# The shared expert's activations beside the scan: turned through memory and in 32x32 blocks on VectorE instead of on TensorE

## The chip, the cores and the metric

One Trainium2 chip, one core of it. The metric is the device time of one execution of the whole program in microseconds (us), the median of several runs.

## The reference

Input is `x` of 2 x 4096 tokens of 1024 values (T = 8192). Two parts work on it.

The first is a Mamba block on all tokens: `xn = layer_norm(x)`, `z = xn @ in_proj.T` (96 channels), a convolution of width 3 along the tokens, `u = silu(conv)`, then a selective scan with 16 states per channel:

```
delta = softplus((u @ W_dt_low.T) @ W_dt.T + b) * 0.001
state[d, n] = exp(delta * A[d, n]) * state[d, n] + delta * u * B[n]     # token after token
y[d] = sum over n of state[d, n] * C[n]  +  u[d] * D[d]
h = y @ out_proj.T + x
```

The second is a mixture of experts on the same normed rows: 32 routed experts, 8 per token, and a shared expert of inner width 1024, `silu(x @ sw_gate) * (x @ sw_up) @ sw_down`. The kernel holds the shared expert as two halves of width 512 (`SH = 2`). The output is the sum of all.

Products are in f32 accuracy: each operand is split into a high part (type fp32r) and the rest, and `product` issues three matmuls, high x high, high x low, low x high.

## The kernel before

The program runs four stages, one after the other: a route stage (norm, routing, `z`, the first half of the shared expert), the scan stage (the scan and the second half of the shared expert), a plan stage, and the expert stage (the routed experts). The change is in the scan stage alone.

**How the scan stage is tiled.** Tokens go in 16 chunks of 512 (`C`), a chunk in 4 tiles of 128 (`J`, `P`). The 96 channels x 16 states make 12 groups of 128 partitions (`NG`), so a chunk of the scan is 12 steps q = 0..11, each a scan along 512 tokens. While chunk s is scanned, the shared expert works on the four tiles of chunk s - 1: tile `t = 4 (s - 1) + k` beside steps q = 3k, 3k + 1, 3k + 2. The first chunk has no tile beside it; after the last chunk four tiles are left without a scan.

**The order of the work** is written out by hand. Each engine has one list of calls in program order, and semaphores tie the lists together.

- TensorE, `ffn_tile` (from line 1283): `gate(t)` (24 matmuls into `pg`), a `collect` of the scan (2 matmuls, the sum over states of an earlier step), `up(t)` (24 matmuls into `pu`), a `collect`, `down_tile(t - 1)` (30 matmuls: 24 for the shared expert's down product, 6 for the Mamba block's output projection, half by half into the buffers `pg` and `pu`), a `collect`, `turn_activated(t)`: four transposes of `sg` into the PSUM tile `ta` (line 1266). `down_tile(t - 1)` waits for `al_ready`, that is for `a_low(t - 1)`, and half by half for `gated(t)` and `activated(t)`, which free `pg` and `pu`.
- ScalarE, `chunk` (from 1147): at q = 3k `gated(t)`, the silu of `pg` into `sg` (1139); in every step `spread`, a load of 512 KB that repeats rows of step sizes and inputs over the states into `rep` (1107, two buffers in turn), `decay`, the exponential `dA` of the next step (1118), `hc_high`, the high part of the step's result; at q = 3k + 2 `a_high(t)`, the high part of the turned activations (1135).
- VectorE, `chunk` (from 1429): at q = 3k + 1 `activated(t)`, which multiplies `pu` into `sg` (1413) and waits for `up(t)`; in every step `advance`, which makes `dBu` (1372), runs the scan (1377) and keeps the last state (1380); some instructions of the next chunk's convolution and softplus; `hc_low` (1387); `summed`, which adds the down product to the output rows (1422, q = 3k + 1 and 3k + 2); at q = 3k + 2 `a_low(t)` (1408).
- GpSimd multiplies each step's scan by `C` and loads the shared expert's inputs; SyncE loads and stores the output rows (`sums`).

`spread` for step q + 2 waits until `dA` and `dBu` of step q, which share its buffer, are made.

The expert stage has the other way of turning activations already: they are stored to a small DRAM tensor, loaded with 4 neighbouring rows side by side, and turned in 32x32 blocks by one VectorE instruction (lines 1826, 1832, 1931); rows of the down weights are arranged to fit.

Of the kernel before, what the change touches and what calls it, by code (L numbers as in the profile page):

```python
# [803 lines left out]
def scan_stage(nc, T, B, io):  # L804
# [4 lines left out]

    (xs_d, z_d, dd_d, out, table, convw, convb, xpT, xpB, xpC, dtT, dtb, alog, dpar, opT, w_all, slots, payload) = io  # L810
    NC = T // C
# [4 lines left out]
    with ExitStack() as ctx:  # L816
# [20 lines left out]
        a_hi = sb("ta_hi", [P, KI, P], F32R)  # L837
        a_lo = sb("ta_lo", [P, KI, P], F32R)
        sums = sb("sums", [P, 2, H])
        bs = [sums[:, q] for q in range(2)]  # L840
        ident = sb("tident", [P, P])

# [24 lines left out]
        dA = ring("dA", [P, C])  # L867
        dBu = ring("dBu", [P, C])
        hs = ring("hs", [P, C])
# [10 lines left out]
        pd = (pg, pu)  # L880
        ta = pb("tta", [P, KI, P])
        yp = [pb(f"yp{i}", [P, C]) for i in range(2)]
# [17 lines left out]
        av_ready = sem("av_ready")  # L900
        ta_done = sem("ta_done")
        ah_ready = sem("ah_ready")
        al_ready = sem("al_ready")
        down_done = sem("down_done")
# [26 lines left out]
        def known(c, n):  # L931
            return isinstance(c, int) and c == n

        def last_of(s):


            return known(s, NC - 1)
# [17 lines left out]
        @block.sync  # L955
        def _(sp):
            def load_z(s, r):
                sp.dma_start(zs[r][:], z_d[:, bass.ds((s + 1) * (C + 2), C + 2)]).then_inc(z_loaded[r], 16)

            def load_sum(t, q):  # L960
                sp.dma_start(bs[q], out[bass.ds(t * P, P)]).then_inc(bs_loaded[q], 16)

            def store_sum(t, q):
                sp.wait_ge(sum_ready, t * 2 + 2)
                sp.dma_start(out[bass.ds(t * P, P)], bs[q]).then_inc(out_stored[q], 16)

            for dst, src in ((cw, convw), (cb, convb), (w_dt, xpT), (w_B, xpB), (w_C, xpC), (w_dtp, dtT),
                             (b_dt, dtb), (a_log, alog), (dp, dpar)):
                sp.dma_start(dst[:], src).then_inc(loaded, 16)
            sp.dma_start(w_o, opT).then_inc(loaded, 16)  # L970
            for s in range(2):
                load_z(s, s)
            sp.wait_ge(wo_ready, 2)
            for n in range(2 * NCH):
                if n >= 2:
                    sp.wait_ge(split_lo, n - 1)
                sp.dma_start(bs[n % 2], w_all[(E + 1) * NCH + n // 2][:, n % 2 * H:n % 2 * H + H])\
                    .then_inc(staged[n % 2], 16)
            for t in range(2):
                sp.wait_ge(split_lo, 2 * NCH - 1 + t)  # L980
                load_sum(t, t)

            def tile(m, k):


                t = m * J + k
                q = k % 2
                first = known(m, 0) and k == 0
                final = known(m, NC - 1)
                if not first:  # L990
                    store_sum(t - 1, 1 - q)
                    if not (final and k == 3):
                        sp.wait_ge(out_stored[1 - q], m * 32 + (k + 1) // 2 * 16)
                        load_sum(t + 1, 1 - q)

            def chunk(s, r):
                if not (known(s, NC - 1) or known(s, NC - 2)):
                    sp.wait_ge(conv_ready, s + 1)
                    load_z(s + 2, r)
                if not known(s, 0):  # L1000
                    for k in range(J):
                        tile(s - 1, k)

            chunks(sp, chunk, ((2, NC - 2),))
            for k in range(J):
                tile(NC - 1, k)
            store_sum(NT - 1, 1)
            for q in range(2):
                sp.wait_ge(out_stored[q], 16 * (NT // 2))

        @block.gpsimd
        def _(pool):
            g = nc.gpsimd
            g.memset(ident[:], 0.0)
            g.memset(gather_f, 1.0).then_inc(consts, 1)
            pool.wait_ge(consts, 1)
            g.affine_select(out=ident[:], in_=ident[:], compare_op=ALU.not_equal, fill=1.0, base=0,
                            pattern=[[-1, P]], channel_multiplier=1)
            g.affine_select(out=gather_f, in_=gather_f, compare_op=ALU.is_ge, fill=0.0, base=0,
# [44 lines left out]
        def _(act):  # L1064
# [33 lines left out]
            def spread(s, r, q):  # L1098
# [5 lines left out]
                if not (known(s, 0) and q < 2):  # L1104
                    act.wait_ge(dA_ready, n - 1)
                    act.wait_ge(dBu_ready, n - 1)
                a.dma_start(rep[q % 2][:].rearrange("p a c -> p (a c)"), bass.AP(
# [12 lines left out]
            def y_high(s, r):  # L1120
                act.wait_ge(y_ready, s * 3 + 1)
                if not (known(s, 0) or known(s, 1)):
                    act.wait_ge(down_done, s * 8 - 8)
                a.activation(y_hi[r][:], yT[:], ACT.Copy).then_inc(y_ready, 1)

            def hc_high(s, q):
# [4 lines left out]
                a.activation(hc_hi[q % 2][:], hc[:], ACT.Copy).then_inc(hh_ready, 1)  # L1131

            def a_high(t):
                act.wait_ge(ta_done, t + 1)
                a.activation(a_hi[:], ta[:], ACT.Copy).then_inc(ah_ready, 1)

# [10 lines left out]
            def chunk(s, r):  # L1147
                for q in range(NG):
                    t = s * J + (q // 3 - J)
                    if q % 3 == 0 and not known(s, 0):  # L1150
                        gated(t)
                    if q + 2 < NG:
                        spread(s, r, q + 2)
# [20 lines left out]
                    if known(s, 0):  # L1174
                        weights_high(q)
                    if q % 3 == 2 and not known(s, 0):
                        a_high(t)

# [14 lines left out]
            for k in range(J):  # L1193
                gated(NT - J + k)
                if k == 0:
                    y_high(NC - 1, 1)
                a_high(NT - J + k)

        @block.tensor
        def _(pe):  # L1200
# [59 lines left out]

            def turn_activated(t):
                pe.wait_ge(av_ready, t + 1)
                if not known(t, 0):
                    pe.wait_ge(al_ready, t)
                for i in range(KI):
                    last = nc.tensor.transpose(ta[:, i], sg[:, i * P:(i + 1) * P], ident[:])
                last.then_inc(ta_done, 1)

            def down_tile(t, chunk_done, j, r, end=False):

                pe.wait_ge(al_ready, t + 1)
                pe.wait_ge(y_ready, chunk_done * 3)
# [8 lines left out]
            def ffn_tile(mth, k, r, between):  # L1283
# [12 lines left out]
                between(2)  # L1296
                turn_activated(t)

# [20 lines left out]
        def _(dve):  # L1319
# [45 lines left out]
            def advance(s, r, q):  # L1365
# [4 lines left out]
                if q == 0:  # L1370
                    dve.wait_ge(rows_ready, s * 3 + 3)
                v.tensor_tensor(dBu[q % 2][:], rep[q % 2][:, 1], Bs[r][:], ALU.mult).then_inc(dBu_ready, 1)
                dve.wait_ge(dBu_ready, n + 1)
                dve.wait_ge(dA_ready, n + 1)
                if not (known(s, 0) and q < 2):
                    dve.wait_ge(hc_ready, n - 1)
                v.tensor_tensor_scan(hs[q % 2][:], dA[q % 2][:], dBu[q % 2][:], state[:, q:q + 1], ALU.mult,
                                     ALU.add).then_inc(scan_done, 1)
# [17 lines left out]
            def y_low(s, r):  # L1396
                dve.wait_ge(y_ready, s * 3 + 2)
                v.tensor_tensor(y_lo[r][:], yT[:], y_hi[r][:], ALU.subtract).then_inc(y_ready, 1)

            def weights_low(q):  # L1400
# [3 lines left out]
                    .then_inc(split_lo, 1)  # L1404

            def a_low(t):
                dve.wait_ge(ah_ready, t + 1)
                v.tensor_tensor(a_lo[:], ta[:], a_hi[:], ALU.subtract).then_inc(al_ready, 1)

# [19 lines left out]
            def chunk(s, r):  # L1429
                for q in range(NG):  # L1430
# [20 lines left out]
                    if q == 1 and not known(s, 0):  # L1451
                        tail(s - 1, 1 - r)
                    hc_low(s, q)
                    if q == 1 and not known(s, 0):
                        y_low(s - 1, 1 - r)
# [4 lines left out]
                    if q % 3 == 2 and begun:  # L1460
                        summed(t - 1, (k - 1) % J, 1)
                    if q % 3 == 2 and ffn:
                        a_low(t)

# [8 lines left out]
            for k in range(J):  # L1473
                t = NT - J + k
                if k == 0:
                    y_low(NC - 1, 1)
                activated(t)
                for h in range(2):
                    summed(t - 1, (k - 1) % J, h)
                a_low(t)  # L1480
            for h in range(2):
# [532 lines left out]
def build(nc, A, T, B):  # L2014
# [9 lines left out]
    with ExitStack() as ctx:  # L2024
# [4 lines left out]
        with ExitStack() as part:  # L2029
# [3 lines left out]
                                   A["rbias"], A["w_all"], cnt_base, slots, payload))  # L2033
            scan_stage(nc, T, B, (xs_d, z_d, dd_d, A["out"], table, A["convw"], A["convb"], A["xpT"], A["xpB"],
                                  A["xpC"], A["dtT"], A["dtb"], A["alog"], A["dpar"], A["opT"], A["w_all"], slots,
# [7 lines left out]
def layouts(x, ln_w, ln_b, in_proj_W, conv_w, conv_b, x_proj_W, dt_proj_W, dt_proj_b, A_log, D_param, out_proj_W,  # L2043
# [15 lines left out]
    def terms(w):  # L2059


        return w.reshape(E, 4, KI, P // 4, H).transpose(0, 2, 1, 3, 4).reshape(E, I, H)

    down = np.concatenate([terms(w_down), sw_down.reshape(SH, I, H)])
    n = E + SH
# [32 lines left out]
```

## Time and profile before

| | |
|---|---|
| median of 3 runs | 11729.98 us (11729.92 to 11731.9) |
| the profiled execution's own time | 11792.17 us |
| its span | 11790.5 us, mean granted TensorE clock 0.983 |
| TensorE matmul | 11326.4 us busy (96%) |
| TensorE weight load | 9288.4 us (79%) |
| VectorE | 4600.6 us (39%) |
| ScalarE | 2987.6 us (25%) |
| GpSimd | 4274.9 us (36%) |
| chain that ended last | TensorE 66%, VectorE 2%, issue 2%, DMA 2%, ScalarE 1% |

Durations come from the one profiled execution, the time from separate runs. A matmul's busy time overlaps that of the next, since they are pipelined: a matmul of 512 columns is shown with 0.39 us while the next begins 0.23 us after it. A share of the whole span mixes stages with different limits; the scan stage lies between about 1440 and 2950 us of the span, the expert stage after it.

### The profile page before, as it was taken

Reading aid. Unit: us, or ns where it says so; the run is one execution under the profiler, and the core shown is the slowest. Engines: PE = TensorE matmul, PEld = TensorE weight load, DVE = VectorE, ACT = ScalarE, POOL = GpSimd, SP = SyncE. Lnnn points to the kernel's source line nnn. Section 1 sums busy time; section 2 is a strip of 40 time slices with the busy share of each in tenths; the row PEclk is TensorE's granted clock in tenths of the full one; section 3 lists DMA queues with packets and bytes.
Section 4 is the critical chain, followed back from the end, with each engine's and each line's share of the span. In section 5 each row is a group of like instructions: output and inputs, shape, how many; then the busy total and the mean of one; then the engine's idle time right before and its main releaser. Section 6 shows DMA issues by size and latency. Waiting matters only on the chain.

```text
span 11790.5 us, 200734 instructions
## 1 busy us (share of the span) xinstructions
PE 11326.4 (96%) x50496; PEld 9288.4 (79%) x50497; DVE 4600.6 (39%) x6239; ACT 2987.6 (25%) x4098; POOL 4274.9 (36%) x4236
## 2 busy tenths in 40 slices
PE   8999779998999999999999999999999999999998
PEld 7877557776888888888888878878887787888887
DVE  5666566664323323333323233232334323223222
ACT  2111144442222222222222222222223222222221
POOL 2555442221333333333333333333333333333333
PEclk9999889999999999999999999999999999999999
DMA  4333266765444444444544454454555545444443
GB/s 157 127 130 125 93 172 175 181 178 151 101 107 106 117 96 117 117 121 113 138 96 117 96 148 104 97 134 96 138 130 169 138 97 152 97 96 117 97 96 84
DMA packets 918209, 1451.51 MB, mean 123 GB/s; under 512 B 314531, under 2 KB 585059, under 8 KB 895049
## 3 DMA queue, kind: packets, MB, share of 16 engines
q0 software_dynamic: 212800, 623.06, 24.7%
q10 hardware_dynamic: 384512, 383.85, 11.6%
q1 hardware_dynamic: 320776, 443.28, 11.4%
q8 instruction: 40, 0.66, 0.0%
q14 instruction: 81, 0.66, 0.0%
HBM read 853.67 MB, written 596.15 MB: 123 GB/s over the span
## 4 chain that ended last, share of the span: by engine, by line
PE 66%; DVE 2%; issue 2%; DMA 2%; ACT 1%; DVEq 1%; ACTq 0%; POOL 0%; SPq 0%; POOLq 0%
PE pd L66 7%; PE pd L68 7%; PE pd L67 7%; PE pg L66 7%; PE pg L68 7%; PE pg L67 7%; PE pu L68 7%; PE pu L67 7%; PE pu L66 7%; DMA activated<-av 1%; DVE w_lo L1908 1%; DMA aq<-activated 1%; ACT w_hi L1817 1%; DVEq L1589 0%; DVE aT L1931 0%
## 5 line engine op out<-in xcount | busy, mean ns | idle before, releaser
L1772 POOL DMA_INDIRECT xq<-xn_rows,idx_q x2124 | 2187.0, 1030 | 936.6 <-issue 486.9
L1780 POOL DMA_INDIRECT out_rows<-y,idx_s x528 | 864.3, 1637 | 4510.0 <-issue 4499.4
L1956 DVE SCALAR_TENSOR_TENSOR av<-pu,scale,sg 128x512 f32<-128x512 f32 x528 | 396.3, 751 | 3610.0 <-PE pu L68 3397.4
L66 PE MATMUL pd<-w_hi,a_hi 128*128 128x512 f32 x4224 | 1661.7, 393 | 122.1 <-DVE a_lo L1935 89.6
L66 PE MATMUL pg<-w_hi,x_hi 128*128 128x512 f32 x4224 | 1645.3, 390 | 47.3 <-DVE x_lo L1924 39.4
L67 PE MATMUL pd<-w_lo,a_hi 128*128 128x512 f32 x4224 | 1654.1, 392 | 0.0
L68 PE MATMUL pd<-w_hi,a_lo 128*128 128x512 f32 x4224 | 1653.6, 391 | 0.0
L66 PE MATMUL pu<-w_hi,x_hi 128*128 128x512 f32 x4224 | 1644.8, 389 | 4.9 <-DVEq L1973 4.8
L67 PE MATMUL pg<-w_lo,x_hi 128*128 128x512 f32 x4224 | 1644.6, 389 | 0.0
L68 PE MATMUL pg<-w_hi,x_lo 128*128 128x512 f32 x4224 | 1644.4, 389 | 0.0
L67 PE MATMUL pu<-w_lo,x_hi 128*128 128x512 f32 x4224 | 1643.6, 389 | 0.0
L68 PE MATMUL pu<-w_hi,x_lo 128*128 128x512 f32 x4224 | 1643.5, 389 | 0.0
L1821 ACT ACTIVATE x_hi<-xT 128x1024 fp32r<-128x1024 f32 x530 | 562.8, 1062 | 3885.6 <-DVE xT L1920 3817.6
L66 PEld LDWEIGHTS pd<-w_hi,a_hi 128*128 128x128 f32 x4224 | 799.7, 189 | 309.9 <-issue 141.2
L66 PEld LDWEIGHTS pg<-w_hi,x_hi 128*128 128x128 f32 x4224 | 793.8, 188 | 213.4 <-DVE x_lo L1924 39.9
L68 PEld LDWEIGHTS pd<-w_hi,a_lo 128*128 128x128 f32 x4224 | 799.2, 189 | 167.7
L67 PEld LDWEIGHTS pd<-w_lo,a_hi 128*128 128x128 f32 x4224 | 800.1, 189 | 165.4
L66 PEld LDWEIGHTS pu<-w_hi,x_hi 128*128 128x128 f32 x4224 | 793.0, 188 | 173.9 <-DVEq L1973 9.7
L67 PEld LDWEIGHTS pg<-w_lo,x_hi 128*128 128x128 f32 x4224 | 793.8, 188 | 164.7
L68 PEld LDWEIGHTS pg<-w_hi,x_lo 128*128 128x128 f32 x4224 | 793.7, 188 | 164.8
L68 PEld LDWEIGHTS pu<-w_hi,x_lo 128*128 128x128 f32 x4224 | 793.0, 188 | 164.5
L67 PEld LDWEIGHTS pu<-w_lo,x_hi 128*128 128x128 f32 x4224 | 793.0, 188 | 164.2
(286 smaller groups left out, 14552.6 us busy)
## 6 DMA issues: line engine op xcount, KB each, us to landing
stage<-in_w_all SPq DMA_DIRECT2D x174, 1024.0 KB, 15.1
activated<-av ACTq DMA_DIRECT2D x528, 256.0 KB
aq<-activated ACTq DMA_DIRECT2D x528, 256.0 KB
rep<-steps ACTq DMA_DIRECT2D x192, 512.0 KB
xq<-xn_rows,idx_q POOLq DMA_INDIRECT x2124
xt<-in_x SPq DMA_DIRECT2D x64, 512.0 KB
xn_rows<-xn SPq DMA_DIRECT2D x64, 512.0 KB, 2.6
xn_turned<-sx_hi SPq DMA_DIRECT2D x64, 512.0 KB
```

The lines of the kernel that those rows point to most:

```text
L66: m(dst, hi, whi[:, cols], start=begin, stop=False)
L67: m(dst, hi, wlo[:, cols], start=False, stop=False)
L68: return m(dst, lo, whi[:, cols], start=False, stop=end)
L1772: g.indirect_dma_start(out=xq[q][:, n], out_offset=None, in_=xn_q, in_offset=bass.IndirectOffsetOnAxis(ap=idx_q[q][:, n:n + 1], axis=0))\
L1780: g.indirect_dma_start(out=out, out_offset=bass.IndirectOffsetOnAxis(ap=idx_s[q][:, 0:1], axis=0), in_=y[q][:], in_offset=None, compute_op ...
L1817: a.activation(w_hi[q][:], stage[q][:], ACT.Copy).then_inc(split_hi[q // 2], 1)
L1821: a.activation(x_hi[q][:].rearrange("p b (g j) -> p b g j", g=4), xT[:].rearrange("p (g b j) -> p b g j", g=4, b=KH), ACT.Copy).then_inc(x ...
L1908: return v.tensor_tensor(w_lo[q][:], stage[q][:], w_hi[q][:], ALU.subtract)\
L1956: v.scalar_tensor_tensor(out=av[:], in0=pu[:], scalar=scale[q][:].bitcast(F32), in1=sg[:], op0=ALU.mult, op1=ALU.mult).then_inc(av_ready, 1)
```

## The change

In the scan stage, the four transposes on TensorE, their identity matrix and their PSUM tile go. In their place ScalarE's queue stores `sg` to the DRAM tensor `activated` (at q = 3k + 2) and loads it into `aq` with four rows side by side (at the next q = 3k); VectorE turns `aq` into `aT` (end of q = 3k); `a_high` and `a_low` of tile t - 1 move into step q = 3k + 1 of tile t. The three semaphores of these steps become one, `a_parts`, which counts them. Since a turned tile then holds its tokens in another order, `y` is split in that order (`by_rows`, `in_rows`), the output rows are loaded and stored in it (`rows`), and the second half's down weights are arranged before the launch (`terms`).

Besides, `dBu` has no buffer of its own any more: the multiply writes back into `rep`, and `spread` waits for the scan of the step whose buffer it takes.

```diff
@@ load and store of the output rows, SyncE
+            def rows(t):
+                return out[bass.ds(t * P, P)].rearrange("(j g) h -> g j h", g=4)
-                sp.dma_start(bs[q], out[bass.ds(t * P, P)]).then_inc(bs_loaded[q], 16)
+                sp.dma_start(bs[q], rows(t)).then_inc(bs_loaded[q], 16)
@@ ScalarE
                 if not (known(s, 0) and q < 2):
-                    act.wait_ge(dA_ready, n - 1)
-                    act.wait_ge(dBu_ready, n - 1)
+                    act.wait_ge(scan_done, n - 1)
...
-                a.activation(y_hi[r][:], yT[:], ACT.Copy).then_inc(y_ready, 1)
+                a.activation(by_rows(y_hi[r]), in_rows(yT), ACT.Copy).then_inc(y_ready, 1)
...
+            def store_activated(t):
+                act.wait_ge(av_ready, t + 1)
+                a.dma_start(a_d.rearrange("a p c -> p a c"), sg[:].rearrange("p (a c) -> p a c", a=4))\
+                    .then_inc(a_stored, 16)
+            def load_activated(t):
+                act.wait_ge(a_stored, t * 16 + 16)
+                if not known(t, 0):
+                    act.wait_ge(a_parts, t * 3 - 2)
+                a.dma_start(aq[:], a_d.rearrange("a (j g) c -> (a j) (g c)", g=4)).then_inc(a_loaded, 16)
             def a_high(t):
-                act.wait_ge(ta_done, t + 1)
-                a.activation(a_hi[:], ta[:], ACT.Copy).then_inc(ah_ready, 1)
+                act.wait_ge(a_parts, t * 3 + 1)
+                if not known(t, 0):
+                    act.wait_ge(down_done, t * 2)
+                a.activation(a_hi[:].rearrange("p b (g j) -> p b g j", g=4),
+                             aT[:].rearrange("p (g b j) -> p b g j", g=4, b=KI), ACT.Copy).then_inc(a_parts, 1)
@@ ScalarE, chunk
+                    if q % 3 == 0 and begun:
+                        load_activated(t - 1)
-                    if q % 3 == 0 and not known(s, 0):
+                    if q % 3 == 0 and ffn:
                         gated(t)
+                    if q % 3 == 1 and begun:
+                        a_high(t - 1)
+                    if q % 3 == 2 and ffn:
+                        store_activated(t)
                     if q + 2 < NG:
                         spread(s, r, q + 2)
...
-                    if q % 3 == 2 and not known(s, 0):
-                        a_high(t)
@@ TensorE
-            def turn_activated(t):
-                pe.wait_ge(av_ready, t + 1)
-                if not known(t, 0):
-                    pe.wait_ge(al_ready, t)
-                for i in range(KI):
-                    last = nc.tensor.transpose(ta[:, i], sg[:, i * P:(i + 1) * P], ident[:])
-                last.then_inc(ta_done, 1)
             def down_tile(t, chunk_done, j, r, end=False):
-                pe.wait_ge(al_ready, t + 1)
+                pe.wait_ge(a_parts, t * 3 + 3)
...
-                turn_activated(t)
@@ VectorE
-                v.tensor_tensor(dBu[q % 2][:], rep[q % 2][:, 1], Bs[r][:], ALU.mult).then_inc(dBu_ready, 1)
+                v.tensor_tensor(rep[q % 2][:, 1], rep[q % 2][:, 1], Bs[r][:], ALU.mult).then_inc(dBu_ready, 1)
...
-                v.tensor_tensor(y_lo[r][:], yT[:], y_hi[r][:], ALU.subtract).then_inc(y_ready, 1)
+                v.tensor_tensor(by_rows(y_lo[r]), in_rows(yT), by_rows(y_hi[r]), ALU.subtract).then_inc(y_ready, 1)
...
+            def turn_activated(t):
+                dve.wait_ge(a_loaded, t * 16 + 16)
+                if not known(t, 0):
+                    dve.wait_ge(a_parts, t * 3)
+                v.transpose(aT[:], aq[:]).then_inc(a_parts, 1)
             def a_low(t):
-                dve.wait_ge(ah_ready, t + 1)
-                v.tensor_tensor(a_lo[:], ta[:], a_hi[:], ALU.subtract).then_inc(al_ready, 1)
+                dve.wait_ge(a_parts, t * 3 + 2)
+                v.tensor_tensor(a_lo[:].rearrange("p b (g j) -> p b g j", g=4),
+                                aT[:].rearrange("p (g b j) -> p b g j", g=4, b=KI),
+                                a_hi[:].rearrange("p b (g j) -> p b g j", g=4), ALU.subtract).then_inc(a_parts, 1)
@@ VectorE, chunk
                     hc_low(s, q)
+                    if q % 3 == 1 and begun:
+                        a_low(t - 1)
...
                         summed(t - 1, (k - 1) % J, 1)
-                    if q % 3 == 2 and ffn:
-                        a_low(t)
+                    if q % 3 == 0 and begun:
+                        turn_activated(t - 1)
@@ ScalarE and VectorE, the four tiles after the last chunk
                 t = NT - J + k
+                load_activated(t - 1)
                 gated(t)
...
+                a_high(t - 1)
+                store_activated(t)
...
+                turn_activated(t - 1)
...
+                a_low(t - 1)
                 activated(t)
```

`begun` is false only for the very first tile, which has no tile before it.

## Rows read from the trace of the kernel before

**Rows 1.** Windows view: us; busy us (instructions) by engine; granted clock; DMA share; GB/s.
```profile
1466.00:1565.00 99.00, 34.59 (x83) 17.32 (x84) 75.00 (x92) 42.86 (x57) 35.06 (x23) 0.57 0.67 171
1565.00:2820.00 1255.00, 1224.65 (x5274) 955.21 (x5275) 805.88 (x1175) 555.89 (x742) 343.19 (x339) 0.99 0.69 178
2820.00:2903.00 83.00, 81.59 (x368) 66.99 (x367) 18.25 (x27) 9.06 (x14) 4.68 (x8) 1.00 0.28 95
```

**Rows 2.** Timeline, TensorE, one tile: start us, duration us, then the instruction.
```profile
2123.14 0.40 PE L1228 MATMUL yp<-hc_hi,gather 128*96 128x512 f32 x1
...
2123.61 0.39 PE L66 MATMUL tpg<-tw_hi,ta_hi 128*128 128x512 f32 x1
...
2130.52 0.40 PE L1228 MATMUL yp<-hc_hi,gather 128*96 128x512 f32 x1
...
2130.98 0.60 PE L1266 MATMUL tta<-tident,tsg 128*128 128x128 f32 x4
2131.34 0.48 PE L66 MATMUL tpg<-tw_hi,tx_hi 128*128 128x512 f32 x1
```

**Rows 3.** Timeline, VectorE, the same tile; in brackets idle time before, and releaser.
```profile
2123.41 0.69 DVE L1413 TENSOR_TENSOR tsg<-tpu,tsg 128x512 f32<-128x512 f32 x1 [0.44 <-PE tpu L68]
2124.68 0.69 DVE L1372 TENSOR_TENSOR dBu<-rep,Bs 128x512 f32<-128x512 f32 x1 [0.58 <-DMA rep<-steps]
2125.49 1.28 DVE L1377 TENSOR_TENSOR_SCAN hs<-dA,state,dBu 128x512 f32<-128x512 f32 x1
...
2129.04 0.69 DVE L1387 TENSOR_TENSOR hc_lo<-hc,hc_hi 128x512 fp32r<-128x512 f32 x1
2129.65 0.68 DVE L1422 TENSOR_TENSOR sums<-tpg,sums 128x512 f32<-128x512 f32 x1
```

**Rows 4.** Timeline, TensorE and VectorE, the chunk's other tiles: `down` starts, `hc_low`.
```profile
2080.08 0.39 PE L66 MATMUL tpg<-tw_hi,ta_hi 128*128 128x512 f32 x1
...
2102.05 0.50 PE L66 MATMUL tpg<-tw_hi,ta_hi 128*128 128x512 f32 x1
...
2143.26 0.39 PE L66 MATMUL tpg<-tw_hi,ta_hi 128*128 128x512 f32 x1
...
2084.18 0.68 DVE L1387 TENSOR_TENSOR hc_lo<-hc,hc_hi 128x512 fp32r<-128x512 f32 x1
...
2105.16 0.68 DVE L1387 TENSOR_TENSOR hc_lo<-hc,hc_hi 128x512 fp32r<-128x512 f32 x1
...
2148.00 0.69 DVE L1387 TENSOR_TENSOR hc_lo<-hc,hc_hi 128x512 fp32r<-128x512 f32 x1
```

**Rows 5.** Timeline, TensorE, around idle times before `down` or at it.
```profile
1646.51 0.47 PE L1228 MATMUL yp<-hc_hi,gather 128*96 128x512 f32 x1 [2.76 <-DVE hc_lo L1387]
1646.81 0.39 PE L1229 MATMUL yp<-hc_lo,gather 128*96 128x512 f32 x1
...
1734.28 0.63 PE L67 MATMUL tpg<-tw_lo,ta_hi 128*128 128x512 f32 x1
...
1821.43 0.74 PE L1228 MATMUL yp<-hc_hi,gather 128*96 128x512 f32 x1 [4.01 <-DVE hc_lo L1387]
...
1822.39 0.63 PE L66 MATMUL tpg<-tw_hi,ta_hi 128*128 128x512 f32 x1
...
1826.23 0.44 PE L66 MATMUL tpg<-tw_hi,ta_hi 128*128 128x512 f32 x1
```

**Rows 6.** Tile view of `tta`: duration ns min/median/max, first and last start.
```profile
L1266 PE MATMUL tta<-tident,tsg x256: 270/272/421, 1565.8 to 2901.1; 128*128 128x128 f32 x128
```

**Rows 7.** Tile views of `activated` and `aq`, the expert stage; columns as in rows 6.
```profile
L1826 ACTq DMA_DIRECT2D activated<-av x528: 377/381/402, 2963.0 to 11734.7; - x176
L1832 ACTq DMA_DIRECT2D aq<-activated x528: 326/332/356, 2966.7 to 11737.0; - x176
L1931 DVE STREAM_TRANSPOSE aT<-aq x528: 711/711/718, 2973.9 to 11741.1; 128x512 f32<-128x512 f32 x176
```

More of the change, by code:

```diff
@@ L804, in scan_stage @@
 def scan_stage(nc, T, B, io):
-    (xs_d, z_d, dd_d, out, table, convw, convb, xpT, xpB, xpC, dtT, dtb, alog, dpar, opT, w_all, slots, payload) = io
+    (xs_d, z_d, dd_d, a_d, out, table, convw, convb, xpT, xpB, xpC, dtT, dtb, alog, dpar, opT, w_all, slots,
+     payload) = io
     NC = T // C
@@ L838, in scan_stage @@
         a_lo = sb("ta_lo", [P, KI, P], F32R)
+        aq = sb("taq", [P, I])
+        aT = sb("taT", [P, I])
         sums = sb("sums", [P, 2, H])
         bs = [sums[:, q] for q in range(2)]
-        ident = sb("tident", [P, P])
         cw = sb("cw", [D, 3])
@@ L867, in scan_stage @@
         dA = ring("dA", [P, C])
-        dBu = ring("dBu", [P, C])
         hs = ring("hs", [P, C])
@@ L880, in scan_stage @@
         pd = (pg, pu)
-        ta = pb("tta", [P, KI, P])
         yp = [pb(f"yp{i}", [P, C]) for i in range(2)]
@@ L900, in scan_stage @@
         av_ready = sem("av_ready")
-        ta_done = sem("ta_done")
-        ah_ready = sem("ah_ready")
-        al_ready = sem("al_ready")
+        a_stored = sem("a_stored")
+        a_loaded = sem("a_loaded")
+        a_parts = sem("a_parts")
         down_done = sem("down_done")
@@ L932, in known, with by_rows, in_rows @@
             return isinstance(c, int) and c == n
+        def by_rows(y):
+            return y[:].rearrange("d (t g j) -> d t g j", t=J, g=4)
+        def in_rows(y):
+            return y[:].rearrange("d (t j g) -> d t g j", t=J, g=4)
         def last_of(s):
@@ L958, in load_z @@
                 sp.dma_start(zs[r][:], z_d[:, bass.ds((s + 1) * (C + 2), C + 2)]).then_inc(z_loaded[r], 16)
+            def rows(t):
+                return out[bass.ds(t * P, P)].rearrange("(j g) h -> g j h", g=4)
             def load_sum(t, q):
-                sp.dma_start(bs[q], out[bass.ds(t * P, P)]).then_inc(bs_loaded[q], 16)
+                sp.dma_start(bs[q], rows(t)).then_inc(bs_loaded[q], 16)
             def store_sum(t, q):
                 sp.wait_ge(sum_ready, t * 2 + 2)
-                sp.dma_start(out[bass.ds(t * P, P)], bs[q]).then_inc(out_stored[q], 16)
+                sp.dma_start(rows(t), bs[q]).then_inc(out_stored[q], 16)
             for dst, src in ((cw, convw), (cb, convb), (w_dt, xpT), (w_B, xpB), (w_C, xpC), (w_dtp, dtT),
@@ L1013, in _ @@
             g = nc.gpsimd
-            g.memset(ident[:], 0.0)
             g.memset(gather_f, 1.0).then_inc(consts, 1)
             pool.wait_ge(consts, 1)
-            g.affine_select(out=ident[:], in_=ident[:], compare_op=ALU.not_equal, fill=1.0, base=0,
-                            pattern=[[-1, P]], channel_multiplier=1)
             g.affine_select(out=gather_f, in_=gather_f, compare_op=ALU.is_ge, fill=0.0, base=0,
@@ L1149, in chunk @@
                     t = s * J + (q // 3 - J)
-                    if q % 3 == 0 and not known(s, 0):
+                    ffn = not known(s, 0)
+                    begun = ffn and not (known(s, 1) and q < 3)
+                    if q % 3 == 0 and begun:
+                        load_activated(t - 1)
+                    if q % 3 == 0 and ffn:
                         gated(t)
+                    if q % 3 == 1 and begun:
+                        a_high(t - 1)
+                    if q % 3 == 2 and ffn:
+                        store_activated(t)
                     if q + 2 < NG:
@@ L1193, in _ @@
             for k in range(J):
-                gated(NT - J + k)
+                t = NT - J + k
+                load_activated(t - 1)
+                gated(t)
                 if k == 0:
                     y_high(NC - 1, 1)
-                a_high(NT - J + k)
+                a_high(t - 1)
+                store_activated(t)
+            load_activated(NT - 1)
+            a_high(NT - 1)
         @block.tensor
@@ L1376, in advance @@
                     dve.wait_ge(hc_ready, n - 1)
-                v.tensor_tensor_scan(hs[q % 2][:], dA[q % 2][:], dBu[q % 2][:], state[:, q:q + 1], ALU.mult,
+                v.tensor_tensor_scan(hs[q % 2][:], dA[q % 2][:], rep[q % 2][:, 1], state[:, q:q + 1], ALU.mult,
                                      ALU.add).then_inc(scan_done, 1)
@@ L1479, in _ @@
                     summed(t - 1, (k - 1) % J, h)
-                a_low(t)
+            turn_activated(NT - 1)
+            a_low(NT - 1)
             for h in range(2):
@@ L2033, in build @@
                                    A["rbias"], A["w_all"], cnt_base, slots, payload))
-            scan_stage(nc, T, B, (xs_d, z_d, dd_d, A["out"], table, A["convw"], A["convb"], A["xpT"], A["xpB"],
+            scan_stage(nc, T, B, (xs_d, z_d, dd_d, a_d, A["out"], table, A["convw"], A["convb"], A["xpT"], A["xpB"],
                                   A["xpC"], A["dtT"], A["dtb"], A["alog"], A["dpar"], A["opT"], A["w_all"], slots,
@@ L2059, in terms @@
     def terms(w):
-        return w.reshape(E, 4, KI, P // 4, H).transpose(0, 2, 1, 3, 4).reshape(E, I, H)
-    down = np.concatenate([terms(w_down), sw_down.reshape(SH, I, H)])
+        return w.reshape(-1, 4, KI, P // 4, H).transpose(0, 2, 1, 3, 4).reshape(-1, I, H)
+    first, second = sw_down.reshape(SH, 1, I, H)
+    down = np.concatenate([terms(w_down), first, terms(second)])
     n = E + SH
```

## The prediction

> **What bounds the kernel now.** I read the view by stretches first, then the order of single instructions. In the 1255 us in which the scan runs beside the shared expert, TensorE is busy 1224.65 us at a granted clock of 0.99; VectorE 805.88, ScalarE 555.89, the DMA engines 0.69 of the time [rows 1]. TensorE sets the pace there and stands idle 30 us in all. So a microsecond that the change puts on TensorE, or during which it makes TensorE wait, is a microsecond of the kernel; work on the other engines is free until TensorE waits for it. The route stage before and the routed experts after are not edited.
>
> Next, one tile on TensorE [rows 2]: after the `up` product comes one `collect` (2123.14), and the `down` product of the tile before follows at once (2123.61). It can, because its split operands were finished a whole product earlier: the transposes of tile t stand at the end of tile t's work (2130.98), and `a_low` has the whole of the next `gate` and `up` to follow. Then VectorE in that tile [rows 3]: once `up` ends it runs `activated` (2123.41), the multiply and the scan of the next step (2124.68, 2125.49), three softplus instructions, `hc_low` (2129.04). All of this lies beside `down`, which needs none of it to start, only `activated` for its second half.
>
> **The change part by part.**
>
> *The new place of `a_low`.* This is the largest term. `down_tile(t - 1)` on TensorE still follows `up(t)`, but it now waits for `a_low(t - 1)`, and VectorE issues that behind `activated(t)`, the next `advance` and `hc_low`. `activated(t)` itself waits for `up(t)`. VectorE works its list in order, so nothing of the chain can run before `up` ends, and TensorE has just two `collect` matmuls to fill the time; then `down`, the next `gate` and everything else on TensorE stand queued behind the wait.
>
> The size comes from the order in the present trace. VectorE's instructions in a row start 0.60 us apart (2129.04 to 2129.65) [rows 3] and a subtraction of this shape takes 0.69 us, so `a_low` would end about 1.3 us after `hc_low` starts. For the four tiles of one chunk, `hc_low` start plus 1.34 us (0.60, 0.69 and 0.05 to TensorE) less the present start of `down` [rows 2 to 4]: 2129.04 + 1.34 - 2123.61 = 6.77; 2084.18 + 1.34 - 2080.08 = 5.44; 2105.16 + 1.34 - 2102.05 = 4.45; 2148.00 + 1.34 - 2143.26 = 6.08. Mean 5.7 us. Part of it is VectorE waiting for the load of `rep` (0.58 us before the multiply at 2124.68 [rows 3]), which a longer tile gives more time; I take 5.5. Tiles affected: `down` of tiles 0 to 58, the ones with a scan beside the next tile: 59. 59 x 5.5 = 324 us. Ends: 59 x 4.45 = 263 and 59 x 6.77 = 399.
>
> *The clock after each gap.* The present trace has gaps at this very place. After one of 4.01 us (1821.43) matmuls went from 0.39 to 0.63 us and came back at 1826.23; after one of 2.76 us (1646.51) they did not slow; at 1734.28 they slowed in a stretch with a shorter gap [rows 5]. That is the lower of the two levels, 1.2 against 2.4 GHz. The 11 matmuls from 1821.43 to 1826.23 took 4.80 us; at the 0.23 us spacing of 2123.14 to 2123.61 [rows 2] (two matmuls in 0.47 us) they take 2.53, so a fall costs 2.3 us. The new gaps are 4.4 to 6.8 us. I take 1.7 us for each, below 2.3 because the smallest of them are near 4.01: 59 x 1.7 = 100 us; ends 0 and 59 x 2.3 = 136. The Trainium skill (TensorE: Matmul & The Clock Gate, HAM oscillation) says that a loop whose bursts of matmuls are parted by waits has its clock throttled again in every round; by that rule this term would be near its upper end and rival B below would go, while the rows show falls after only some gaps.
>
> *The transposes leave TensorE.* Four per tile, 256 in all [rows 6]. In one tile they start at 2130.98 and the next `gate` at 2131.34 [rows 2]: 0.36 us. 64 x 0.36 = 23 us gained, all of it on the path.
>
> *The turn on VectorE.* A 128x512 turn takes 0.711 us in the expert stage, which already works in this way [rows 7]. It is put at the end of the step before `up` ends; in the tile of rows 3 VectorE stood idle 0.44 us before `activated`, and the multiply behind it waited 0.58 us for its load, so 0.7 us is nearly covered: nothing, and up to 0.3 us a tile if the load comes early, which the ends above hold. The Trainium skill (VectorE: DVE Perf Modes, Rules for kernel authors) gives a 128x128 transpose to TensorE where PSUM will do as the destination, which speaks against the edit. By the rows the engine hardly matters: 0.36 against 0.711 us, the latter on an engine with room; with that rule the sum would be the same.
>
> *Store and load of the activations.* Two transfers of 256 KB a tile on ScalarE's queue. From the issue of the store to the turn the expert stage shows 2973.9 - 2963.0 = 10.9 us for its first tile and 11741.1 - 11734.7 = 6.4 us for its last [rows 7]. From `activated(t)` to the next tile's turn there is at least the `down` of 6.9 us (2123.61 to 2130.52, 30 matmuls of 0.23) [rows 2] and the next `gate` of 24 x 0.23 = 5.5 us, plus the new gap. So they are hidden under the scan, at nothing; their cover gone, they cost as in rival C. At the end of the stage only the last `down` covers: 6.4 to 10.9 us against 6.9, plus 0.711 - 0.36; I put 3 us, ends 0 and 5.
>
> *`rep` freed after the scan instead of before it, `dBu` in place.* The load of the step after next starts one scan (1.28 us [rows 3]) later. Beside the shared expert the load that matters is issued behind `gated` anyway: nothing. In the scan's first chunk, 99 us with no shared expert beside it and VectorE busy 75.00 [rows 1], it can add 12 x 1.28 = 15 us at most; most of these steps are VectorE's, so 3, ends 0 and 15.
>
> *The rest.* Rows of `out` in another order are the same 4 KB rows; the weight rows are arranged before the launch; the strided y splits (once a chunk) stand behind `a_low` while VectorE would wait for `down`. Nothing.
>
> Sum: 324 + 100 - 23 + 3 + 3 = 407 us. Against its own profiled execution (11792.2 us) that is 12,199; that execution is 62 us above the median of the runs, in stages that the change leaves alone, so I add to the median: 11,730 + 407 = 12,137.
>
> **The rivals.** A, the forecast: 12,137 us. For it: the order of VectorE's list, and a gap like it that cost clock.
>
> B, the gaps come but the clock mostly holds, since the bursts between them are long (5.5 + 5.5 + 6.9 us of products): 11,730 + 324 - 17 = 12,037. For it: the gap of 2.76 us without a fall. Against: the new ones are all longer than 4.01.
>
> C, the transfers get in the way. The loads of `rep` run on the same queue as the new store and load, with the DMA engines busy 0.69 already [rows 1]. If each tile's critical load came behind one of 256 KB and lost 4 us (the round trip of 10.9 less 6.9 us), the scan, `hc_low` and `a_low` move with it: 59 x 4 = 236 more, 12,373. Against: at that moment the new transfers have long been issued, and a longer tile thins the traffic.
>
> D, on the other side: faster. Its place is the wait of `down`; it decides when `a_low(t - 1)` ends before the `collect` after `up(t)`. Then there are no gaps, the 23 us of the transposes are gained and the present 30 us of idle time might shrink: 11,707, at best 11,677. It would need VectorE to run `a_low` ahead of `activated`; the diff puts it three calls behind.
>
> E, the change doesn't pace anything because another wait stood there already: within 20 us of before. The rows show `down` right behind `collect`, so hardly.
>
> **How the numbers follow.** Chances: A 0.73, B 0.14, C 0.09, D 0.02, E 0.02. A's own ends: 263 + 59 - 23 = 299 (half the falls at 2 us) and 399 + 136 - 23 + 20 = 532, so 12,029 to 12,262; the range takes in B a little below: 11,985 to 12,265. What a measurement of this kernel can tell from no change is about 0.2%, 23 us. Faster by more 0.02, within it 0.02, slower 0.96.
>
> **What would show it.** Right: in the view of waits, TensorE waiting for `ta_lo` before `down` some 59 times, 4 to 7 us each, together near 320; the stretch from the first gate of the shared expert to the end of the scan about 1255 + 400 us; matmuls of 0.63 us at the head of most `down` products and a mean clock clearly under 0.99; 64 turns of 0.71 us on VectorE, no transposes on TensorE. Wrong: `down` still following `collect` at once (D), gaps without slow matmuls (B), VectorE's long waits being on `rep` or `aq` loads (C), or a gap well under 4 us, which would mean that the chain behind `activated` is shorter than read here.

## The result and the profile after

The changed kernel takes 12,342.9 us (median of 5; 12,321.3 to 12,354.0) against 11,730.0: ratio 1.0519, 95% interval 1.0508 to 1.053. It is slower by 613 us where 407 were forecast, outside the range. The direction and the chain of waits were as forecast; one edit that was costed at nothing costs 204 us, and the experiments below show which.

First the windows view of the changed kernel, for the stretch that answers to the second line of [rows 1] (us; busy us by engine; granted clock; DMA share; GB/s).

```profile
1510.00:3380.00 1870.00, 1351.55 (x5156) 1036.83 (x5157) 852.42 (x1253) 579.73 (x752) 370.42 (x346) 0.84 0.54 138
```

About the same work fills 1870 us instead of 1255. TensorE's busy time rose by 127 us only, which is mostly slower matmuls (clock 0.84 instead of 0.99); the rest is idle time. The DMA engines are busy 0.54 of the time instead of 0.69, so the transfers became thinner on the whole, and yet one of them comes later, as the lines below show. That will matter.

The view of waits, TensorE, from the first tile to the end of the stage (who waited for whom: us in total, times, longest):

```profile
PE tpg L66 <- DVE ta_lo L1438: 443.6, 56, 14.0
PE yp L1261 <- DVE hc_lo L1411: 70.0, 17, 11.2
...
PE tpg L66 <- ACT y_hi L1132: 33.2, 6, 9.3
```

`down` waits 62 times; the six waits put down to `y_hi` stand at the same place, in the first tile of a chunk, where `a_low` ends at about the same time. Now the third tile of a chunk, as in [rows 2, 3]. Timelines of TensorE and then VectorE in the changed kernel:

```profile
2186.65 0.39 PE L1262 MATMUL yp<-hc_lo,gather 128*96 128x512 f32 x1
2197.69 0.79 PE L66 MATMUL tpg<-tw_hi,ta_hi 128*128 128x512 f32 x1 [10.65 <-DVE ta_lo L1438]
2198.28 0.63 PE L67 MATMUL tpg<-tw_lo,ta_hi 128*128 128x512 f32 x1
...
2201.66 0.40 PE L66 MATMUL tpg<-tw_hi,ta_hi 128*128 128x512 f32 x1
```

```profile
2186.74 0.65 DVE L1445 TENSOR_TENSOR tsg<-tpu,tsg 128x512 f32<-128x512 f32 x1
2191.91 0.69 DVE L1396 TENSOR_TENSOR rep<-rep,Bs 128x512 f32<-128x512 f32 x1 [4.52 <-DMA rep<-steps]
2192.72 1.28 DVE L1401 TENSOR_TENSOR_SCAN hs<-dA,state,rep 128x512 f32<-128x512 f32 x1
...
2196.27 0.69 DVE L1411 TENSOR_TENSOR hc_lo<-hc,hc_hi 128x512 fp32r<-128x512 f32 x1
2196.87 0.69 DVE L1438 TENSOR_TENSOR ta_lo<-taT,ta_hi 128x512 fp32r<-128x512 f32 x1
```

The chain is the forecast one, instruction by instruction: `activated`, multiply, scan, `hc_low`, `a_low`, then `down`, its first matmuls at 0.63 us. What was not forecast is the 4.52 us in it: the load of `rep`, 0.58 us late in [rows 3], is now late by 4.5. The issues in the queues of ScalarE (`rep`) and SyncE (output rows), changed kernel:

```profile
2179.89 0.60 ACTq L1115 DMA_DIRECT2D rep<-steps  x1
```

```profile
2177.00 0.59 SPq L977 DMA_DIRECT2D out_rows<-sums  x1
2189.98 0.57 SPq L973 DMA_DIRECT2D sums<-out_rows  x1
```

and the same places in the kernel before:

```profile
2116.67 0.59 ACTq L1107 DMA_DIRECT2D rep<-steps  x1
```

```profile
2113.80 0.36 SPq L965 DMA_DIRECT2D out_rows<-sums  x1
2116.57 0.33 SPq L961 DMA_DIRECT2D sums<-out_rows  x1
```

`rep` takes 12.0 us from issue to landing (2179.89 to 2191.91) instead of 8.0 (2116.67 to 2124.68 in [rows 3]). SyncE issues its load as soon as the store before it has landed: that takes 13.0 us now (9 to 13 over the stage, 12.2 in the median) and took 2.8 (2.6 to 9.1 over the stage, about 3 in the median). The bytes are the same.

**The balance.** Counted over the timeline from the first `gate` of the stage to the last, which are 1928.5 us apart instead of 1337.6, 591 more: idle time before TensorE's instructions 525.6 against 35.4 us, 490 more; matmuls of the shared expert's products and the output projection that are shown with over 0.55 us 620 against 48, at 0.43 instead of 0.23 us apart, 114 more; the transposes 23 less. Together 581. Behind the last `gate`, the last `down` waits 14.0 us (1.4 before) and the expert stage's first `gate` 47.2 (39.5 before): another 20.

### The profile page after: what moved, and what is told of

The parts are those of the page before. It is cut to its first block, busy times and chain, and to the rows that moved or that the text cites. A ratio compares the mean times of both kernels' runs of the same rounds, so it can differ in the third digit from the quotient of the medians.

```text
span 12344.4 us, 200595 instructions
## 1 busy us (share of the span) xinstructions
PE 11407.6 (92%) x50240; PEld 9344.1 (76%) x50241; DVE 4647.7 (38%) x6303; ACT 3006.3 (24%) x4098; POOL 4302.5 (35%) x4234
## 4 chain that ended last, share of the span: by engine, by line
PE 61%; DVE 3%; issue 2%; DMA 2%; ACT 1%; ACTq 1%; DVEq 1%; SPq 0%; POOL 0%; POOLq 0%
PE pd L66 7%; PE pd L68 7%; PE pd L67 7%; PE pg L66 7%; PE pg L68 7%; PE pg L67 7%; PE pu L68 7%; PE pu L67 7%; PE pu L66 7%; DVE w_lo L1945 2%; DMA activated<-av 1%; ACT w_hi L1854 1%; DMA aq<-activated 1%; ACTq L1626 0%; DVE aT L1968 0%
## 5 line engine op out<-in xcount | busy, mean ns | idle before, releaser
L66 PE MATMUL pg<-w_hi,x_hi 128*128 128x512 f32 x4224 | 1645.7, 390 | 54.7 <-DVE x_lo L1961 47.2
```

The lines of the kernel that those rows point to most:

```text
L66: m(dst, hi, whi[:, cols], start=begin, stop=False)
```

## The experiments

Theory 1: the loss has two parts, the new place of `a_low`, and the row order of the output, whose one transfer per tile is slow and makes `rep` late. Rivals: the new store and load of 256 KB make `rep` late; or `rep` does because it is freed a scan later. Times are medians; each ratio is to the kernel before on the same chip, with its 95% interval.

**Plain row order.**

```diff
-                return out[bass.ds(t * P, P)].rearrange("(j g) h -> g j h", g=4)
+                return out[bass.ds(t * P, P)]
```

> The changed kernel with one edit undone: the output rows are loaded and stored in their plain order (so the rows of the shared expert's part land in another order than the reference's; the work is the same). Theory 1 (the row order slows these two transfers, they share engines with the loads of rep, and rep then lands 3 to 4 us late in steps 8 and 11 and at the chunk's start): the gaps before down fall from 10.2 to about 6.8 us in the third tile of a chunk and from 9.6 to about 6.1 in the fourth, some 150 us in all, 12,150 to 12,200 us; store to next load on SyncE's queue falls from about 12 to 3 to 7 us. Rival (the new 256 KB store and load on ScalarE's queue make rep late): no change, 12,320 to 12,350. Rival (rep is freed a scan later): no change either.

Measured: 12,139.1 us, ratio 1.035 (1.0333 to 1.0367). Its waits of TensorE, and two issues of SyncE, those that answer to the ones above:

```profile
PE tpg L66 <- DVE ta_lo L1438: 288.0, 54, 8.9
...
PE tpg L66 <- ACT y_hi L1132: 31.5, 6, 5.3
PE yp L1261 <- DVE hc_lo L1411: 30.0, 17, 4.1
```

```profile
2224.63 0.35 SPq L977 DMA_DIRECT2D out_rows<-sums  x1
2227.40 0.33 SPq L973 DMA_DIRECT2D sums<-out_rows  x1
```

And VectorE in the third tile that follows this store:

```profile
2234.38 0.65 DVE L1445 TENSOR_TENSOR tsg<-tpu,tsg 128x512 f32<-128x512 f32 x1
2234.95 0.86 DVE L1396 TENSOR_TENSOR rep<-rep,Bs 128x512 f32<-128x512 f32 x1
```

One line takes back 204 us; SyncE's next load follows its store in 2.8 us again, the multiply no longer waits for `rep`, and in the median the gap of the third tile is 6.5 us instead of 10.2, of the fourth 6.5 instead of 9.6. Both rivals, which expected no change, fall as the cause of the late `rep`.

**The same rows in four transfers.**

```diff
-                sp.dma_start(bs[q], rows(t)).then_inc(bs_loaded[q], 16)
+                for g in range(4):
+                    sp.dma_start(sums[g * 32:g * 32 + 32, q], rows(t, g)).then_inc(bs_loaded[q], 16)
```

(the store likewise; `rows` takes the group's number; the counts of the waits times four)

> The changed kernel with the row order kept, but each block of output rows moved by four transfers of 32 rows instead of one whose outermost dimension is 4. Theory 1a (the shape of the one transfer spreads it badly, an outermost dimension of 4): as with plain rows, 12,150 to 12,200 us. Theory 1b (rows 16 KB apart in memory are slow in themselves): no gain, 12,300 or more.

Measured: 12,157.6 us, 1.0368 (1.0351 to 1.0386). The rows lie just as scattered as in the changed kernel, and 185 of the 204 us come back: it is the shape of the one transfer.

**16 groups and 2 groups.** In `rows`, `g=16` and `g=2`:

> The changed kernel with rows taken in 16 groups of 8 instead of 4 groups of 32, in one transfer (another row order than the reference's, the same work; rows lie 64 KB apart). If the outermost dimension of the transfer sets how many of the 16 engines share it: store to next load about as with plain rows, 12,130 to 12,180 us. If it is the scattered rows: 12,300 or more.

> The changed kernel with rows taken in 2 groups of 64 instead of 4 of 32, in one transfer (another row order than the reference's, the same work). If the outermost dimension sets the share of the engines: store to next load about twice the 12 us of four groups, and slower than the changed kernel, 12,500 us or more. If scattering alone costs, fewer jumps, not slower than 12,343.

Measured: 12,185.2 us, 1.0388 (1.037 to 1.0405), with 16 groups; 12,687.3 us, 1.081 (1.0788 to 1.0832), with 2 (two executions only). SyncE's queue, 16 groups and then 2:

```profile
2188.30 0.60 SPq L977 DMA_DIRECT2D out_rows<-sums  x1
2192.35 0.57 SPq L973 DMA_DIRECT2D sums<-out_rows  x1
```

```profile
2175.05 0.54 SPq L973 DMA_DIRECT2D sums<-out_rows  x1
2175.79 0.76 SPq L977 DMA_DIRECT2D out_rows<-sums  x1
2216.95 0.54 SPq L973 DMA_DIRECT2D sums<-out_rows  x1
```

Store to next load: 2.8 us in plain order, 4.0 with 16 groups, 12.2 in the median with 4, 41 here with 2 (17 to 42 over the stage, 35 in the median; the other buffer's load, issued at 2175.05, may still be in flight ahead of the store, so this is not the time of one transfer). The time of the kernel rises as the outermost dimension falls, though the rows lie furthest apart with 16. With 2 groups the output rows themselves come late as well:

```profile
PE tpg L66 <- DVE sums L1454: 333.8, 53, 12.0
```

The Trainium skill (DMA: Bandwidth & Descriptors, Why a DMA increments its semaphore by 16 and not by 1) says why: a transfer is spread over the largest number of engines, up to 16, that divides the outermost dimension of both sides. By that rule 4 groups leave the transfer to 4 of the 16 engines, and a transfer that is spread over more of them, like `rep`, ends when its share on the crowded ones ends. These runs agree with it, and so do the packets counted on SyncE's queue (packets, MB, share): plain order, 16 groups, 4 groups (the changed kernel), 2 groups, and four transfers of 32 rows.

```profile
q1 hardware_dynamic: 320776, 443.28, 10.8%
q1 hardware_dynamic: 320776, 443.28, 11.5%
q1 hardware_dynamic: 319240, 443.27, 11.0%
q1 hardware_dynamic: 318984, 443.27, 10.5%
q1 hardware_dynamic: 326920, 443.30, 11.4%
```

The bytes are the same to 0.03 MB. The 64 tiles have 128 loads and stores of output rows. With 16 groups no packet is missing, with 4 groups 1,536 are, 12 a transfer, with 2 groups 1,792, 14 a transfer; four transfers in place of one bring 6,144 more, 16 for each of the 384 transfers added. That is what comes out if every transfer ends in one small packet for each engine that carries it, and the engines are 16, 16, 4 and 2. No view here shows the single engines, and that the load of `rep` is held up on the crowded ones is inferred from this.

**The row order alone, in the kernel before** (`rows` as in the change, nothing else):

> The kernel before with one edit added: output rows loaded and stored in the changed kernel's order, by one transfer whose outermost dimension is 4 (the rows then land in another order than the reference's; the work is the same). Theory: the transfer alone makes rep late and the scan's chain paces the tile even where a_low is early, 11,900 to 12,150 us, with waits of collect for hc_low. Rival (the slow transfer only hurts by lengthening the new wait of down): at the time of before within 40 us.

Measured: 12,014.7 us, 1.0244 (1.0227 to 1.0262): 285 us by this edit alone. The waits:

```profile
PE yp L1231 <- DVE hc_lo L1390: 208.6, 56, 10.9
```

Here `a_low` is early, so `collect` meets the late scan instead of `down`. Theory 1 holds, and the rival that the slow transfer only lengthens the new wait falls.

**`a_low` ahead of `activated`**, alone and then with the rows in four transfers:

```diff
+                    if q % 3 == 1 and begun:
+                        a_low(t - 1)
                     if q % 3 == 1 and ffn:
                         activated(t)
...
                     hc_low(s, q)
-                    if q % 3 == 1 and begun:
-                        a_low(t - 1)
```

> The changed kernel with one call moved: a_low(t - 1) ahead of activated(t) in VectorE's list, everything else as changed. The theory of the prediction (down waits because a_low stands behind activated, the multiply, the scan and hc_low): the waits of down for ta_lo fall from 444 us to under 100, the slow matmuls at the head of down mostly go, 11,800 to 11,950 us, the rest being collects that wait for hc_low since rep still lands late. Rival (the late rep and with it the scan's own chain set the pace of a tile): only the part up to the scan's pace is won, 12,050 or more, with the waits moved to collect.

> Both edits: rows in four transfers and a_low ahead of activated. If the new place of a_low and the late rep are the whole of the loss: 11,700 to 11,780 us, at the kernel before or 20 us under it for the transposes that left TensorE. If something else in the change costs (store and load of the activations, rep freed after the scan, the turn on VectorE): 11,850 or more.

Measured: 12,191.6 us, 1.0391 (1.0374 to 1.0408), alone; 11,847.7, 1.0097 (1.008 to 1.0114), with both. Waits of the first, then of the second:

```profile
PE yp L1261 <- DVE hc_lo L1411: 313.1, 66, 12.3
PE tpg L66 <- DVE ta_lo L1438: 72.9, 44, 14.0
```

```profile
PE yp L1263 <- DVE hc_lo L1413: 85.7, 24, 10.5
PE tpg L66 <- DVE ta_lo L1440: 51.8, 46, 2.8
```

My expectation for the first, 11,800 to 11,950, was wrong and the rival right: the wait for `ta_lo` went, and with `rep` still late most of it came back as waits for `hc_low`. Moving the call wins 151 us while the transfer is slow and 310 once it isn't (12,157.6 to 11,847.7). So both causes hide each other in part. The second kernel (`e4` from here on) keeps 118 us that neither theory names: some 50 of them stand in the waits for `ta_lo` above, and some 50 in the waits for `hc_low` in the first tiles of the chunks (81 us against 31 before).

**`rep` freed after the scan, `dBu` in place, in the kernel before:**

```diff
-                    act.wait_ge(dA_ready, n - 1)
-                    act.wait_ge(dBu_ready, n - 1)
+                    act.wait_ge(scan_done, n - 1)
```

(and the multiply writes into `rep`, from which the scan reads)

> The kernel before with one edit added: dBu written back into rep, and the load of rep waiting for the scan instead of for dA and dBu. Prediction's step: 0 to 15 us, only in the first chunk. Rival (the later load costs a part of what the changed kernel loses beside the shared expert, where the kernel with both other edits undone is still 118 us slower): 11,780 to 11,850 us.

Measured: 11,728.5 us, 0.9998 (0.9988 to 1.0007). It costs nothing there.

**What is left: three orders of the turn.** All have the rows in four transfers. The first has store and load on SyncE's queue, the turn and `a_low` at the head of step 3k and `a_high` ahead of `gated`; the second has `e4`'s order with store and load on SyncE's queue; the third is the second with a quarter of the bytes of the new transfers (its edit below is against the second).

> The turn as in the changed kernel, with rows in four transfers, and the store and load of the activations on SyncE's queue, the turn and a_low at the head of step 3k in VectorE's list, a_high ahead of gated in ScalarE's. If what is left in the kernel with both edits (118 us) is ScalarE standing in load_activated for a store that lands behind the loads of rep: 11,700 to 11,760 us, no gap of more than 3 us before a collect at the chunk's start, and down behind collect without a wait. If it is the traffic of the new transfers or the later load of rep: 11,800 or more, with the same gaps at the chunk's start.

> The kernel with both edits (rows in four transfers, a_low ahead of activated), and the store and load of the activations issued from SyncE instead of ScalarE, so that ScalarE no longer stands in front of gated until the store has landed; turn, a_high and a_low where they were. If that stand is most of the 118 us left: 11,730 to 11,780 us. If it is that the two new transfers share the DMA engines with rep, whoever issues them: 11,820 to 11,880, with gaps before the collect at the chunk's start as before.

> The same, with a quarter of each store and load moved (one of four column blocks; the rest of aq is zero, so the result of the shared expert's second half is wrong in three quarters of its inner width; every wait and instruction stays). If the traffic of the two transfers is what is left: 60 us or more under the kernel with whole transfers. If it is the order on the queues: the same within 20 us.

```diff
-                sp.dma_start(a_d.rearrange("a p c -> p a c"), sg[:].rearrange("p (a c) -> p a c", a=4))\
-                    .then_inc(a_stored, 16)
+                sp.dma_start(a_d[0], sg[:, 0:P]).then_inc(a_stored, 16)
...
-                sp.dma_start(aq[:], a_d.rearrange("a (j g) c -> (a j) (g c)", g=4)).then_inc(a_loaded, 16)
+                sp.dma_start(aq[0:32], a_d[0].rearrange("(j g) c -> j (g c)", g=4)).then_inc(a_loaded, 16)
```

Measured: 11,884.5 us, 1.0128 (1.0112 to 1.0145); 11,864.6, 1.0107 (1.009 to 1.0124); 11,857.5, 1.0104 (1.0087 to 1.0121). Neither of the first two gains anything on the 11,847.7 of `e4`, so the expectation that most of the 118 us is ScalarE standing ahead of `gated` until the store has landed found no support. The quarter moves the time by 7 us, inside the intervals: in this order of the calls the traffic of the new transfers is not it. The second brought a cost of its own. Groups of ScalarE's table loads ahead of the silu, here and in `e4` (busy us, mean ns | idle before, releaser):

```profile
L1161 ACT ACT_TABLE_LOAD x41 | 52.6, 1283 | 227.1 <-PE tpg L68 186.6 <-issue 40.5
```

```profile
L1163 ACT ACT_TABLE_LOAD x42 | 53.9, 1283 | 52.1 <-issue 51.5
```

With a wait for the store placed behind the wait for `gate`, the table load of 1.28 us waits for `gate` too and comes after it, in most tiles. So this run does not separate what it was meant to.

**The turn between multiply and scan.** `a_high` behind the first `dA` of a tile, `a_low` behind that scan (behind `hc_low` in the chunk's first step), and the wait for `gate` last. Against the second of the three orders, in part:

```diff
+                if not known(t, 0):
+                    act.wait_ge(a_stored, t * 16)
                 act.wait_ge(gate_done, t + 1)
-                if not known(t, 0):
-                    act.wait_ge(a_stored, t * 16)
...
+                if turn is not None:
+                    turn_activated(turn)
                 dve.wait_ge(dBu_ready, n + 1)
                 dve.wait_ge(dA_ready, n + 1)
```

> A version meant to have no wait of down left: rows in four transfers, the store and load on SyncE's queue, the turn put between the multiply and the scan of step 3k + 1 on VectorE (which waits there for dA), a_high behind that step's dA on ScalarE, a_low behind the scan (behind hc_low in the chunk's first step), and ScalarE's wait for the store put ahead of its wait for gate, so that the table load of the silu is issued before the gate product ends. If what was left in e4 and e9 (115 to 135 us) is the order on the queues: 11,700 to 11,750 us, waits of down for ta_lo under 15 us in all. If the turn through memory has a cost that no order hides: 11,800 or more.

Measured: 11,796.6 us, 1.0054 (1.004 to 1.0068), between the two expectations and close to the second. `down` waits for `ta_lo` once. The rest:

```profile
PE yp L1254 <- DVE hc_lo L1406: 102.8, 48, 6.7
```

75 us of it stand in the first tiles of the chunks, where the kernel before has 31: the scan's first steps, whose `rep` loads follow the store of the next chunk's step sizes, are late there. In one such tile:

```profile
2121.30 0.59 ACTq L1124 DMA_DIRECT2D rep<-steps  x1
```

```profile
2133.94 0.69 DVE L1389 TENSOR_TENSOR rep<-rep,Bs 128x512 f32<-128x512 f32 x1 [4.51 <-DMA rep<-steps]
```

Which of the remaining differences (the new transfers, the rows in four, VectorE's extra 0.7 us) makes them so was not tried. No version beat the kernel before.

## Why the prediction was wrong

**The step that failed** is the last one, "The rest": "Rows of `out` in another order are the same 4 KB rows ... Nothing." The bytes are the same, the transfer isn't. The term was put at nothing by the bytes, and it measured 204 us: with 4 as its outermost dimension the store holds up SyncE's next load for 12 us instead of 3 and makes `rep` 4 us late, on the very chain that the new wait hangs on. Undone, it gives 12,139 us; the sum was 12,137. That the two agree to 2 us is luck, since single terms are off by 2 to 7. In the kernel before alone the row order costs 285 us.

**The new place of `a_low`**: 324 us forecast. With plain rows `down` waits 317 in all (288.0 + 31.5 less the 2.8 at the stage's end). By tile of a chunk 5.1, 3.5, 6.5 and 6.5 us in the median, where the subtraction from [rows 2 to 4] gave 5.4, 4.5, 6.8 and 6.1. Right, and the working held, to 2% in the sum and 1 us in a single tile. (Its 0.05 us from VectorE to TensorE stands in no row; in the tile shown above it is 0.13, from 2196.87 + 0.69 to 2197.69.)

**The clock**: 100 forecast; with plain rows 580 slow matmuls against 48, 106 us. Nearly every gap of 3 us or more was followed by some 6 to 14 matmuls at the lower level, also the 3.5 us of the second tiles, so rival B falls. The Trainium skill's rule in the prediction (TensorE: Matmul & The Clock Gate, HAM oscillation) fits these runs better than the few falls of [rows 5] did.

**The transposes**: 0.36 us a tile gained; not tried alone, but the balances close with it, for plain rows 304 + 106 - 23 = 387 of the 394 us between first and last `gate`. **The turn**: 0.704 us where [rows 7] gave 0.711. It was not tried alone; with plain rows the balance leaves 7 us for what of it shows and for all else:

```profile
L1434 DVE STREAM_TRANSPOSE taT<-taq x64: 698/704/712, 1527.0 to 3451.5; 128x512 f32<-128x512 f32 x64
```

**Store and load**: forecast at nothing under the scan; no more than those 7 us with plain rows, and moving a quarter of the bytes changed the time by 7. Whether they have a part in the 118 us of `e4` is open. At the end of the stage 1.4 us with plain rows, 3 forecast. **`rep` freed later**: 3 forecast, 0 measured in the kernel before.

**Rival C** (chance 0.09) named the symptom, `rep` late by 4 us, and 12,373 us, and its sign, VectorE's long waits being on `rep` loads, is in the trace; but it put them to another carrier, the two new transfers, so its closeness to 12,343 is luck. It asked the right question, what else the load of `rep` shares its engines with, and didn't put it to the transfers that were merely rearranged. Rivals D and E are out.

## What to carry to other kernels

When an edit rearranges a transfer, read its shape and not its bytes: the outermost dimension decided here whether a 512 KB store took about 3 or 12 us, and the price was paid by another queue's loads while the mean DMA share went down. When a producer moves in an in-order list, subtract from the trace what stands between it and its consumer; that gave the sum to a few per cent here, and single tiles to 1 us. And when two causes lie on the same chain, undo both separately and together, since either alone shows too little.

## What the runs showed of the hardware that was not expected

The same 512 KB with an outermost dimension of 128, 16, 4 and 2 held up SyncE's next load for 2.8, 4.0, 9 to 13 and 17 to 42 us (with 2 perhaps behind another load), the queue's packets fell by 12 and 14 a transfer with 4 and 2, and the kernel with 4 lost 204 us while its DMA share fell from 0.58 (plain rows) to 0.54. On ScalarE, with a second wait behind the wait for `gate`, the silu followed its table load of 1.28 us without a pause in 47 of 61 tiles, so that the load hid behind no wait; in `e4` it was 5 of 61, and with the two waits in the other order 29 (counted over the timelines). Reading `y` with a stride of four elements made ScalarE's copy of it 1.13 us instead of 0.63, once a chunk; what of it shows is within the 7 us that the balance leaves with plain rows.
